# Attention weights written to PSUM as well, and the turned sums in one bank, in the edge loop of a graph attention kernel

**Profiler page.** The page is one execution under the profiler, slowest core; times in us unless marked ns, Lnnn a source line. Parts: engine busy times, 40 slices in busy tenths (PEclk is TensorE's granted clock), DMA queues, the critical chain, the costliest instruction groups (busy, mean ns, idle before and its releaser), DMA issues. The chain is left out here.

```text
span 4708.5 us, 76906 instructions
## 1 busy us (share of the span) xinstructions
PE 3830.0 (81%) x19332; PEld 3176.6 (67%) x19333; DVE 3158.4 (67%) x8279; ACT 1078.0 (23%) x4010; POOL 3386.4 (72%) x3437
## 2 busy tenths in 40 slices
PE   6899898898999888889788977777777777777778
PEld 5777777777777777777567755556555556555555
DVE  1877777677677777777646866666666666666657
ACT  3100000000000000000034433333333333333324
POOL 3677777777777777777557777777777777777752
PEclk9877877778777788787787555555555555555558
DMA  8666666666666666666424222222222222222224
GB/s 284 186 177 178 186 180 178 179 182 182 176 180 183 181 180 176 182 178 180 149 84 98 60 61 61 61 61 61 61 61 61 60 60 59 60 61 61 61 61 150
DMA packets 376028, 593.47 MB, mean 126 GB/s; under 512 B 151297, under 2 KB 204519, under 8 KB 374487
## 3 DMA queue, kind: packets, MB, share of 16 engines
q0 software_dynamic: 132880, 330.18, 27.3%
q1 hardware_dynamic: 241544, 255.24, 18.3%
q10 hardware_dynamic: 1552, 7.43, 0.4%
HBM read 551.16 MB, written 40.54 MB: 126 GB/s over the span
## 5 line engine op out<-in xcount | busy, mean ns | idle before, releaser
L393 POOL DMA_INDIRECT kv_g<-kv_table,idx x1661 | 1690.0, 1017 | 564.1 <-issue 497.6
L1065 POOL DMA_INDIRECT xg<-xl_table,idx x1661 | 1587.8, 956 | 518.6 <-issue 497.7
L1130 PEld LDWEIGHTS ps_sum<-pw,xg 128*128 128x128 f32 x3328 | 741.0, 328 | 165.8 <-DVE pws L1271 165.4
L1130 PE MATMUL ps_sum<-pw,xg 128*128 128x64 f32 x3328 | 819.3, 428 | 4.3 <-DVE pws L1271 2.2
L452 PE MATMUL ps_sum<-kv_g,hot 128*64 128x136 f32 x3328 | 609.2, 340 | 242.7 <-issue 237.4
L1117 PE MATMUL ps_tops<-ident,top 128*64 128x128 f32 x832 | 286.2, 448 | 522.6 <-DVE top L1243 522.5
L452 PEld LDWEIGHTS ps_sum<-kv_g,hot 128*64 128x64 f32 x3328 | 483.3, 168 | 311.5 <-issue 307.0
L438 PE MATMUL ps_pair<-w,eat 128*128 128x128 f32 x3328 | 620.3, 344 | 5.2 <-issue 5.2
L438 PEld LDWEIGHTS ps_pair<-w,eat 128*128 128x128 f32 x3328 | 527.6, 242 | 109.4 <-issue 71.5
L442 PE MATMUL ps_pair<-qw,hott 64*128 64x128 f32 x3328 | 589.3, 328 | 2.7 <-DMA qw<-q_table 2.7
L1229 DVE SCALAR_TENSOR_TENSOR ps_lg<-raw 128x256 f32<-128x256 f32 x416 | 185.5, 446 | 577.4 <-ACT raw L1178 570.6
(11 more groups left out here) (160 smaller groups left out, 4686.7 us busy)
## 6 DMA issues: line engine op xcount, KB each, us to landing
eat<-in_edges SPq DMA_DIRECT2D x416, 256.0 KB
local<-local_table SPq DMA_DIRECT2D x416, 128.0 KB
kv_g<-kv_table,idx POOLq DMA_INDIRECT x1661
xg<-xl_table,idx POOLq DMA_INDIRECT x1661, 2.5
qw<-q_table SPq DMA_DIRECT2D x416, 32.0 KB
adw<-ad_row SPq DMA_DIRECT2D x416, 32.0 KB, 4.9
kv_table<-kv_out SPq DMA_DIRECT2D x25, 512.0 KB, 2.6
xl_table<-xl SPq DMA_DIRECT2D x25, 264.0 KB, 2.7
```

The costliest lines, as they stand in the source:

```text
L393: nc.gpsimd.indirect_dma_start(out=kv[:, u, k, 0:2 * D], out_offset=None, in_=m["kv_table"], in_offset=bass.IndirectOffsetOnAxis(ap=idx[:, ...
L1065: nc.gpsimd.indirect_dma_start(out=xg[:, u, k], out_offset=None, in_=m["xl_table"], in_offset=bass.IndirectOffsetOnAxis(ap=idx[:, u // B, ...
L1130: nc.tensor.matmul(ps_sum[:, b, 0:W], xg[:, u, k, 0:D], pw[:, b, k], start=(k == 0), stop=(k == K - 1))
```

**Timings so far.**

- time, median of 3: 4700.83 us (4694.28 to 4713.5)
- profiled execution: 4710.52 us, span 4708.5 us
- busy in the span: PE 81%, GpSimd 72%, VectorE 67%, ScalarE 23%
- GpSimd, L393, gathers of layer 0: x1661, 1690.0 us, mean 1017 ns
- granted TensorE clock, 300 to 1200 and 1200 to 2200 us: 0.77 and 0.78 of full speed
- granted TensorE clock, 2400 to 4700 us (layer 1): 0.55

**Computes.**

```python
Q = (x @ WQ).reshape(N, H, dh)
K = (x @ WK).reshape(N, H, dh)
V = (x @ WV).reshape(N, H, dh)
Eh = (edge_attr @ WE).reshape(-1, H, dh)
score = K[src] * Q[dst] / jnp.sqrt(jnp.float32(dh)) * Eh
score = jnp.exp(jnp.clip(score.sum(-1, keepdims=True), -5.0, 5.0))
msg = V[src] * score
wV = jax.ops.segment_sum(msg, dst, num_segments=N)
Z = jax.ops.segment_sum(score, dst, num_segments=N)
h_attn = (wV / (Z + ATTN_EPS)).reshape(N, D)
...
x = _layernorm(x + _L0_gnn_ref(...))
x = _layernorm(x + _L1_gnn_ref(...))   # a second graph attention layer and two dense layers
```

**Change tried.** ScalarE computes the exponential twice: first into a new PSUM tile `ps_weight`, from which VectorE takes the weights for its product with V, then into `kv` as before, from which TensorE sums them. A new semaphore, `weights_kept`, tells of the second. To make room in PSUM the two buffers of `ps_turn` share one bank instead of lying in two, and the wait before the turning matmuls asks for one more addition, so that VectorE no longer reads one half while TensorE writes the other.

```diff
-        weighed, valued, summed, added = sem("weighed"), sem("valued"), sem("summed"), sem("added")
+        weighed, weights_kept, valued, summed, added = sem("weighed"), sem("weights_kept"), sem("valued"), sem("summed"), sem("added")
...
-        ps_turn = ps("ps_turn", [P, 2, CE])
+        ps_turn = ps("ps_turn", [P, 2, CE // 2])
+        ps_weight = ps("ps_weight", [P, 2, CE // 2])[:, :, 0:K * H]
...
                 pe.wait_ge(valued, c + 1)
+                pe.wait_ge(weights_kept, c + 1 + LEAD)
                 pe.wait_ge(sums_out, c - 1 + LEAD)
...
                 pe.wait_ge(sums_out, c + 1 + LEAD)
-                pe.wait_ge(added, c - 1 + LEAD)
+                pe.wait_ge(added, c + LEAD)
...
-            lead(act, [sums_out], LEAD)
+            lead(act, [sums_out, weights_kept], LEAD)
...
                 act.wait_ge(scored, c + 1)
+                nc.scalar.activation(ps_weight[:, u % 2], score[:, u % 2], ACT.Exp).then_inc(weighed, 1)
                 nc.scalar.activation(kv[:, u, :, 2 * D:ROW0], score[:, u % 2].rearrange("p (k h) -> p k h", h=H),
-                                     ACT.Exp).then_inc(weighed, 1)
+                                     ACT.Exp).then_inc(weights_kept, 1)
...
                 dve.wait_ge(gated, c + 1 + LEAD)
+                dve.wait_ge(weights_kept, c - 1 + LEAD)
                 nc.vector.tensor_reduce(score[:, b], prod[:].rearrange("p (h d) -> p h d", d=DH), AX,
...
-                nc.vector.tensor_tensor(values, values, kv[:, u, :, 2 * D:ROW0].unsqueeze(3).to_broadcast([P, K, H, DH]),
+                weights = ps_weight[:, u % 2].rearrange("p (k h) -> p k h", h=H)
+                nc.vector.tensor_tensor(values, values, weights.unsqueeze(3).to_broadcast([P, K, H, DH]),
                                         ALU.mult).then_inc(valued, 1)
```

**After the run.** The edit saved 2.0% of the run time.

| | before | after |
|---|---|---|
| time, median of 8 | 4704.34 us (4694.28 to 4713.5) | 4611.21 us (4604.33 to 4617.3) |
| ratio to before | | 0.9801, 95% interval 0.9787 to 0.9814 |
| profiled span | 4708.5 us | 4615.0 us |
| gathers of layer 0, x1661: busy, mean | 1690.0 us, 1017 ns | 1582.4 us, 953 ns |

The account below looks back on a forecast made before the run. GpSimd's issue of four gathers per chunk, 5.29 us, was taken to bound layer 0's edge loop. Sum: 4701 - 111 + 10 = 4600 us, 8 times in 10 between 4576 and 4645.

Parts of the forecast that it names:

- the term: Layer 0 edge loop, GpSimd gathers: removing what lies above 0.95 us each saves 1661 x (1.017 - 0.950) = 111 us.
- The gather that the prediction read: Layer 0 gather overlapping the product of V (L576): 1.67 us, 0.72 more, about the 0.68 that L576 lasts.
- The other half of the reading: Under L563, one operand from PSUM and one from SBUF, as L576 after the change, a gather keeps its 0.95 us.
- The additions: Layer 0: second exponential, 0.23 us per chunk on ScalarE, and the shared bank's stricter wait lie off GpSimd's path.
- the prediction's way to the other side: Chain TensorE, VectorE, ScalarE, lengthened 0.23 us in 416 chunks, becomes the limit as the clock falls: about 4727 us; slower 0.03.
- the 10 us: Layer 0: TensorE, following at 5.02 us per chunk with 0.27 of 0.58 idle used up, may fall behind: 10 us.

**Why the prediction was right, with one margin too small.**

**Main cause.** The kernel became faster because GpSimd's gathers of K and V rows, which set the pace of layer 0's edge loop, are no longer held up by VectorE's product of V with the weights once its second operand lies in PSUM. They became shorter by 107.6 us in all (1661 gathers, mean 1017 to 953 ns), while that product itself went from 672 to 670 ns. With the weights put back into SBUF, in a tile of their own and with everything else of the change kept, the kernel took 4712.53 us against 4715.99 before it (ratio 1.0004, 0.9987 to 1.002) and the mean gather from 300 to 2200 us was 1011 ns. So the gain hangs on the PSUM operand alone, and not on the new order of waits, the shared bank or the tile `kv`. This held as forecast, with 111 us for the term.

**What a collision costs.** The prediction took the 0.72 us that one gather needed above 0.95 for the length of the product, 0.68 us. The trace says otherwise: a gather that starts while the product runs, or up to 0.3 us ahead of it, ends later by the time from its own start to the product's end, less about 0.12 us. This fits each of the 310 gathers of the kernel before that the product made longer from 200 to 2200 us, to 0.02 us; together they are 106 of the 111 us that all gathers there take above 0.945 us each. Of those starting 0.05 to 0.15 us into the product, each took 0.42 us more on average (161 of them), and with the weights in an SBUF tile of their own 0.42 again (137); with the weights in PSUM 0.00 (126). A gather of the kernel before that begins 0.28 us ahead of the product takes 1.77 us:

```profile
1221.08 1.77 POOL L393 DMA_INDIRECT kv_g<-kv_table,idx  x1 [0.30 <-issue]
...
1221.36 0.68 DVE L576 TENSOR_TENSOR kv_g<-kv_g 128x512 f32<-128x512 f32 x1
```

The product's end lies 0.96 us after the gather's start, and the gather takes 0.82 us more than 0.95. Gathers that start 0.35 us or more ahead of the product lose nothing to it. The one at 1221.08 us was already held when the product began, by the turned one-hot, the VectorE operation in front of it that builds the one-hot matrix for Q[dst] (L555 before, L558 after). The gather that the prediction read had likewise begun 0.18 us ahead of the product, so that its 0.72 us came near 0.68 by chance. The sum didn't suffer, because it took the mean over all gathers and not the single case. The other half of the reading, that a product with one operand in PSUM leaves the gather alone, was drawn from a gather that began 0.01 us ahead of such a product (L563); it holds for the 64 gathers that start in the first 0.4 us of L563 too, with 0.00 us more.

The Trainium skill (SBUF — State Buffer, section Who interferes with whom) says that a VectorE instruction with two SBUF inputs contends with a GpSimd instruction that reads SBUF, through a read interface that they share. The 0.42 us with the weights in SBUF and the 0.00 us with them in PSUM agree. The same section infers that such a product leaves the writing of DMA descriptors alone; the indirect gathers of this case, which take their row numbers from SBUF, were held all the same.

**Is GpSimd the limit?** The claim was that what the gathers lose, the layer loses. One gather per chunk fewer took 393 us off the kernel before (4705.79 to 4312.72 us), more than the whole change, so it was the limit. It still is after the change: it waits for TensorE in only 12.2 of 1800 us.

**The additions.** The prediction held that the second exponential and the stricter wait lie off the path. Under GpSimd's pace that is so: without the second exponential the kernel took 4631.94 us (ratio 0.9831), no less than with it (4611.21 us, ratio 0.9801). With the weights in an SBUF tile and all additions kept, it took as long as the kernel before (ratio 1.0004). It isn't so in general. With three gathers per chunk, where TensorE and VectorE set the pace, the change made the kernel 36 us slower (4312.72 to 4348.38 us), as TensorE idled 0.10 us more per chunk ahead of the sums. Which of the additions costs that (the second exponential, the extra waits of TensorE and VectorE, the shared bank) was not separated. So a cost like the one in the prediction's way to the other side (the second exponential lengthens the chain through TensorE, VectorE and ScalarE, and the kernel ends at 4727 us) can exist; with four gathers per chunk it isn't on the limiting path.

**What was mis-sized.** The forecast took 10 us off the gain for TensorE falling behind and came to 4600 us; 4611 us was measured, within the range. In the profiled execution 13.1 us more went to waits for TensorE's slots and 6.8 us more to the load between the layers, which the forecast didn't have, against 7.0 us less of issue. Both waits come from one execution each, and they vary by as much: in the changed kernel and its variants with four gathers, the waits for TensorE's slots come to 30.9 to 47.4 us, and the longest wait for that load is 30.7 to 43.4 us.

The reason given for the 10 us didn't hold. Of TensorE's idle time ahead of the sums, 0.58 us per chunk before, 0.27 was to be used up by the faster pace; it was 219.4 / 358 = 0.61 after. Nothing was used up, because TensorE ran at a higher granted clock, 0.83 instead of 0.78. Stretches of 300 to 2100 us (length, busy us of PE, PEld, DVE, ACT, POOL, then granted clock, DMA share, GB/s), before:

```profile
300.00:2100.00 1800.00, 1595.60 (x9552) 1372.53 (x9552) 1308.50 (x2728) 168.58 (x682) 1385.04 (x1363) 0.78 0.64 180
```

and after:

```profile
300.00:2100.00 1800.00, 1580.65 (x10018) 1358.50 (x10016) 1366.92 (x2863) 219.43 (x1074) 1363.59 (x1432) 0.83 0.66 189
```

TensorE does 5% more matmuls in these 1800 us, and is busy for 15 us less. The prediction hadn't forecast the higher clock, and why it came no run shows.

**What is left.** The few longer gathers after the change lie under the turned one-hot (L558), an operation with one input from SBUF and its output in SBUF (54 gathers, 7 us), and under the clip of the scores, 0.20 us long and of the same kind (51 gathers, 4 us). One under the turned one-hot:

```profile
1618.25 0.47 DVE L558 TENSOR_SCALAR hott<-local,line 64x512 f32<-64x512 f32 x1
1618.36 1.18 POOL L394 DMA_INDIRECT kv_g<-kv_table,idx  x1 [0.30 <-issue]
...
1618.65 0.67 DVE L581 TENSOR_TENSOR kv_g<-kv_g,ps_weight 128x512 f32<-128x512 f32 x1
```

The gather is held to the end of L558 and no further. All that gathers take above 0.945 us comes to 13 us in the 1585 gathers of 200 to 2200 us, against 111 us in 1511 before.

**What to carry to other kernels.**

Where GpSimd's indirect DMAs set the pace, look at the spread of their durations and at what VectorE runs when a long one starts; a VectorE operation with both operands in SBUF can be moved out of their way by letting its producer write one operand to PSUM, even at the price of computing it twice on an idle engine. First make sure which engine is the limit: the same change was worth 93 us with four gathers per chunk and cost 36 us with three.

**What the runs showed of the hardware.**

- A VectorE operation of the kinds above held a gather only if it had begun before the gather, or followed directly on one that had, and still ran some 0.12 us after the gather's start. What began later cost nothing: the turned one-hot (behind a comparison with an operand in PSUM) beginning 0 to 0.2 us after it added 0.00 us in 41 cases, the product with two SBUF operands beginning 0.35 to 0.75 us after it 0.00 us in 85 cases, all in the kernel before.
- A held gather isn't always let in between two VectorE operations. From the turned one-hot to the product with two SBUF operands it stayed held (0.82 us more, where the one-hot's end alone gives 0.22). From the comparison with both operands in SBUF to the turned one-hot it got in: gathers starting 0.05 to 0.15 us into the comparison took 0.15 to 0.23 us more, up to the comparison's end. Why the two differ stays open.
- TensorE's granted clock was 0.78 before and 0.83 after from 300 to 2100 us, and 0.95 in both kernels with three gathers per chunk from 300 to 1900 us. Its idle time alone doesn't explain this: in all it grew from 204 to 219 us with the change, and its pauses of over 1.5 us came to 105 us before and 89 us after. With three gathers from 300 to 1900 us there were none in the kernel before and 33 in the changed one (56 us). What raised the clock stays open.
- Where the whole group ran at one level, the eight matmuls that make Eh for a chunk took 1.16 us at 2.4 GHz and 2.08 us at 1.2 GHz (217 and 68 groups of the changed kernel from 300 to 1900 us), so the work of TensorE per chunk is no fixed number to set against another engine's pace.
- Not every VectorE operation from SBUF to SBUF holds a gather: in the kernel before, 41 gathers began 0.1 to 0.4 us into the sum over each head (TENSOR_REDUCE, L568, 0.69 us) and took 0.00 us more.
